# Attention output turned on VectorE in 32 by 32 blocks, and silu made by ScalarE alone

### What is the reference?

```python
expert = argmax(cond_8)                        # one expert for each sequence
up   = x @ W_up[expert].T + b_up               # (8, 256, 256)
gate = x @ W_gate[expert].T + b_gate
c    = (silu(up) * gate) @ W_down[expert].T + b_down
q, k, v = heads(c @ Wq + bq), heads(c @ Wk + bk), heads(c @ Wv + bv)
attn = softmax(q @ k.T / sqrt(8) + alibi)      # heads 0-7 look back, heads 8-15 look ahead
x1   = x + heads_back(attn @ v) @ Wf + bf
P    = (x1 @ W_base.T + b_base + 2 * lora(x1)) @ U1     # folded into one matrix G per sequence
out  = x1 + gelu(P @ V1 + b1) @ U2 @ V2 + b2
```

### What was edited?

PV's result is no longer turned whole by TensorE. VectorE transposes the bank O in 32 by 32 blocks into OT (128 x 512), divides there, and transposes the quotient (128 x 256) in blocks into OnT. The rows of Wf are packed in another order to fit. The copies OS and OnT of ScalarE, the six transposes of TensorE for each sequence and their slots in the PSUM orders are gone; the division moves from unit 3 to unit 1 of the next sequence and the projection from unit 2 of the one after to unit 3 of the next. In the first stage ScalarE applies Silu to up with its bias, where it applied Sigmoid and VectorE multiplied. The late pieces (low_rank, out_project, take_p) are placed anew.

```diff
@@ -64,23 +64,16 @@
     if _m < S_LAST:
         S_ORDER.append(("S", _m + LEAD))
         if _u == 3 and _i >= 1:
-            S_ORDER.append(("turn", _i - 1))
-        if _u == 2 and _i >= 2:
-            S_ORDER.append(("out", _i - 2))
+            S_ORDER.append(("out", _i - 1))
     T_ORDER += [("T", 2 * _m), ("T", 2 * _m + 1)]
     if _u == 2 and _i + 1 < B:
         T_ORDER.append(("max", _i + 1))
-    if _u == 0 and _i >= 2:
-        T_ORDER.append(("on", _i - 2))
 S_AT = {x: n for n, x in enumerate(S_ORDER)}
 T_AT = {x: n for n, x in enumerate(T_ORDER)}
 S_EARLY = LEAD + 1
 
-L_ORDER = [("out", 4), ("P", 0), ("turn", 5), ("P", 1), ("out", 5), ("turn", 6), ("P", 2), ("out", 6), ("turn", 7),
-           ("out", 7), ("P", 3)]
+L_ORDER = [("P", 0), ("P", 1), ("out", 5), ("P", 2), ("out", 6), ("out", 7), ("P", 3)]
...
-            def sigmoid_up(b, p):
+            def silu_of_up(b, p):
                 act.wait_ge(up_done, b + 1)
+                wait(act, hid_done, b - 1)
                 for h in range(HC):
                     cols = slice(h * SEQ, (h + 1) * SEQ)
-                    nc.scalar.activation(sig_up[p][:, cols], up_ps[p][:, cols], ACT.Sigmoid,
-                                         bias=wexp[b][:, BU0 + h:BU0 + h + 1]).then_inc(sig_done, 1)
+                    nc.scalar.activation(silu_up[p][:, cols], up_ps[p][:, cols], ACT.Silu,
+                                         bias=wexp[b][:, BU0 + h:BU0 + h + 1]).then_inc(silu_done, 1)
...
-            def take_o(i):
-
-                act.wait_ge(pv_done, UNITS * (i + 1))
-                wait(act, on_done, i)
-                nc.scalar.activation(OS[:, :], O_ps, ACT.Copy).then_inc(o_taken, 1)
-
-            def take_ont(i):
-                n = T_AT["on", i]
-                act.wait_ge(t_done, n + 1)
-                wait(act, x1_done, i)
-                nc.scalar.activation(OnT[:, :], T_ps[n % 3][:, 0:SEQ], ACT.Copy).then_inc(ont_taken, 1)
...
-            def silu(b, p):
-
-                dve.wait_ge(sig_done, 2 * b + 2)
-                for h in range(HC):
-                    cols = slice(h * SEQ, (h + 1) * SEQ)
-                    nc.vector.scalar_tensor_tensor(out=silu_up[p][:, cols], in0=up_ps[p][:, cols],
-                                                   scalar=wexp[b][:, BU0 + h:BU0 + h + 1], in1=sig_up[p][:, cols],
-                                                   op0=ALU.add, op1=ALU.mult).then_inc(silu_done, 1)
...
-            def normalise(i, ps):
-
-                src = ps.rearrange("p (n u) -> p n u", u=32)
-                rd = rden[:, :].rearrange("p (n a) -> p n a", a=2)
-                nc.vector.reciprocal(rd, src[:, :, 16:32:HD]).then_inc(rden_done, 1)
+            def normalise(i):
+
+
+                dve.wait_ge(pv_done, UNITS * (i + 1))
+                nc.vector.transpose(OT[:, :].rearrange("p (q h u) -> p h q u", h=2, u=32),
+                                    O_ps.rearrange("p (h q u) -> p h q u", h=2, u=32)).then_inc(o_taken, 1)
+                dve.wait_ge(o_taken, i + 1)
+                src = OT[:, :].rearrange("p (n u) -> p n u", u=32)
+                nc.vector.reciprocal(rden[:, :].rearrange("p (n c) -> p n c", c=2), src[:, :, 16:32:HD])\
+                    .then_inc(rden_done, 1)
                 dve.wait_ge(rden_done, i + 1)
-                wait(dve, ont_taken, i)
                 nc.vector.tensor_tensor(
-                    On[:, :, :].rearrange("p t (n a d) -> p (t n) a d", a=2, d=HD),
-                    src[:, :, 0:16].rearrange("p n (a d) -> p n a d", a=2),
-                    rden[:, :].rearrange("p (n a o) -> p n a o", a=2, o=1).broadcast_to([128, 2 * NT * 4, 2, HD]),
+                    On[:, :].rearrange("p (n c d) -> p n c d", c=2, d=HD),
+                    src[:, :, 0:16].rearrange("p n (c d) -> p n c d", c=2),
+                    rden[:, :].rearrange("p (n c o) -> p n c o", c=2, o=1).broadcast_to([128, 2 * NT * 4, 2, HD]),
                     ALU.mult).then_inc(on_done, 1)
+                dve.wait_ge(on_done, i + 1)
+                nc.vector.transpose(OnT[:, :], On[:, :]).then_inc(ont_done, 1)
...
@@ -590,25 +554,20 @@
                 i, u = m // UNITS, m % UNITS
                 if m < S_LAST:
                     reduce_unit(m + LEAD)
-                    if u == 3 and i >= 1:
-                        dve.wait_ge(s_done, S_AT["turn", i - 1] + 1)
-                        normalise(i - 1, s_bank(("turn", i - 1))[:, 0:512])
-                    if u == 2 and i >= 2:
-                        dve.wait_ge(s_done, S_AT["out", i - 2] + 1)
-                        residual(i - 2, s_bank(("out", i - 2))[:, 0:SEQ])
-                elif m == S_LAST + 1:
-                    residual(4, late(("out", 4))[:, 0:SEQ])
+                if u == 1 and i >= 1:
+                    normalise(i - 1)
+                if u == 3 and 1 <= i < 6:
+                    dve.wait_ge(s_done, S_AT["out", i - 1] + 1)
+                    residual(i - 1, s_bank(("out", i - 1))[:, 0:SEQ])
+                if m == S_LAST + 1:
                     take_p(0)
                 elif m == S_LAST + 2:
-                    normalise(5, late(("turn", 5)))
+                    take_p(1)
+                    residual(5, late(("out", 5))[:, 0:SEQ])
                 elif m == S_LAST + 3:
-                    take_p(1)
-                elif m == S_LAST + 6:
-                    residual(5, late(("out", 5))[:, 0:SEQ])
+                    take_p(2)
                 elif m == S_LAST + 7:
-                    normalise(6, late(("turn", 6)))
-                elif m == S_LAST + 8:
-                    take_p(2)
+                    residual(6, late(("out", 6))[:, 0:SEQ])
...
-            residual(6, late(("out", 6))[:, 0:SEQ])
-            normalise(7, late(("turn", 7)))
+            normalise(7)
+            residual(7, late(("out", 7))[:, 0:SEQ])
+            take_p(3)
             take_q(0)
-            residual(7, late(("out", 7))[:, 0:SEQ])
             finish(0)
-            take_p(3)
             for u in range(1, PAIRS):
                 take_q(u)
...
-            def turn_o(i, ps):
-                pe.wait_ge(o_taken, i + 1)
-                for h in range(2):
-                    for t in range(NT):
-                        last = nc.tensor.transpose(ps[:, (2 * t + h) * 128:(2 * t + h + 1) * 128],
-                                                   OS[:, h * SEQ + t * 128:h * SEQ + (t + 1) * 128], A("ident"))
-                return last
-
-            def turn_on(i, ps):
-                pe.wait_ge(on_done, i + 1)
-                for t in range(NT):
-                    last = nc.tensor.transpose(ps[:, t * 128:(t + 1) * 128], On[:, t, :], A("ident"))
-                return last
-
             def out_project(i, ps):
-                pe.wait_ge(ont_taken, i + 1)
+                pe.wait_ge(ont_done, i + 1)
                 return nc.tensor.matmul(ps, A("wf"), OnT[:, :], start=True, stop=True)
...
@@ -973,56 +912,39 @@
                 if u == 1 and i >= 1:
                     pv(i - 1, 3)
                     pv(i - 1, 4)
-                if m < S_LAST:
-                    if u == 3 and i >= 1:
-                        s_free(("turn", i - 1))
-                        turn_o(i - 1, s_bank(("turn", i - 1))[:, 0:512]).then_inc(s_done, 1)
-                    if u == 2 and i >= 2:
-                        s_free(("out", i - 2))
-                        out_project(i - 2, s_bank(("out", i - 2))[:, 0:SEQ]).then_inc(s_done, 1)
+                if u == 3 and 1 <= i < 6:
+                    s_free(("out", i - 1))
+                    out_project(i - 1, s_bank(("out", i - 1))[:, 0:SEQ]).then_inc(s_done, 1)
                 if u == 2 and i + 1 < B:
                     turn_max(i + 1)
-                if u == 0 and i >= 2:
-                    x = ("on", i - 2)
-                    t_free(x)
-                    turn_on(i - 2, T_ps[T_AT[x] % 3]).then_inc(t_done, 1)
                 if m == S_LAST + 1:
-                    out_project(4, late(("out", 4))[:, 0:SEQ]).then_inc(late_done, 1)
                     low_rank(0)
                 if m == S_LAST + 2:
-                    turn_o(5, late(("turn", 5))).then_inc(late_done, 1)
+                    low_rank(1)
+                    out_project(5, late(("out", 5))[:, 0:SEQ]).then_inc(late_done, 1)
                 if m == S_LAST + 3:
-                    low_rank(1)
-                if m == S_LAST + 6:
-                    out_project(5, late(("out", 5))[:, 0:SEQ]).then_inc(late_done, 1)
+                    low_rank(2)
                 if m == S_LAST + 7:
-                    turn_o(6, late(("turn", 6))).then_inc(late_done, 1)
+                    out_project(6, late(("out", 6))[:, 0:SEQ]).then_inc(late_done, 1)
                 if m == S_LAST + 8:
-                    low_rank(2)
                     ff_up(0, 0)
                     ff_up(0, 1)
 
             pv(7, 2)
-            t_read(T_ORDER[T_LAST2])
-            turn_on(6, T_ps[2]).then_inc(last_on, 1)
             pv(7, 3)
```

(56 more changed lines are left out.)

### What does the profiler show before the change?

The page is one execution under the profiler, slowest core; times in us unless marked ns, Lnnn a source line. Parts: engine busy times, 40 slices in busy tenths (PEclk is TensorE's granted clock), DMA queues, the critical chain, the costliest instruction groups (busy, mean ns, idle before and its releaser), DMA issues.

```text
span 151.0 us, 5550 instructions
## 1 busy us (share of the span) xinstructions
PE 132.6 (88%) x2380; PEld 86.7 (57%) x2380; DVE 89.4 (59%) x154; ACT 89.6 (59%) x175; POOL 40.4 (27%) x77
## 2 busy tenths in 40 slices
PE   6879999989886957899899798997999999999770
PEld 2357888667554655667667486674766554342110
DVE  1046644696977698889777887878734141244331
ACT  3034586626383278786858677685876885764500
POOL 8970763664373563010202001020100000000000
PEclk9999999999999999999999999999999999999997
DMA  3999856876720000432507135000000000001111
GB/s 85 319 347 272 321 139 208 211 187 169 176 71 4 7 4 9 118 98 67 149 13 172 50 78 135 9 4 4 4 9 7 0 4 0 0 0 69 74 69 69
DMA packets 15352, 14.09 MB, mean 93 GB/s; under 512 B 1248, under 2 KB 13024, under 8 KB 15200
## 3 DMA queue, kind: packets, MB, share of 16 engines
q1 hardware_dynamic: 14896, 12.75, 29.9%
q10 hardware_dynamic: 432, 0.99, 2.0%
HBM read 6.26 MB, written 1.05 MB: 48 GB/s over the span
## 4 chain that ended last, share of the span: by engine, by line
PE 72%; DVE 17%; DMA 4%; ACT 2%; issue 2%; SPq 1%
PE bank L853 11%; PE pair L750 6%; PE pair L760 5%; PE bank L760 5%; DVE mx L524 5%; PE pair L645 5%; PE bank L664 5%; DVE mx L533 4%; PE pair L938 3%; PE bank L679 3%; PE bank L750 3%; PE bank L959 3%; PE bank L673 3%; PE bank L655 3%; PE bank L949 3%; PE pair L892 3%
## 5 line engine op out<-in xcount | busy, mean ns | idle before, releaser
L418 ACT ACTIVATE PB<-bank 128x512 f32<-128x512 f32 x80 | 43.4, 594 | 16.5 <-PE bank L760 15.7
L750 PE MATMUL pair<-cb 64*64 64x128 bf16 (+1 forms) x192 | 18.9, 246 | 9.3 <-DVE mx L535 3.6
L760 PE MATMUL pair<-stack 62*64 62x64 bf16 (+3 forms) x512 | 25.6, 229 | 0.0
L760 PE MATMUL bank<-stack 64*64 64x64 bf16 (+3 forms) x512 | 25.3, 229 | 0.0
L853 PE MATMUL bank<-PB,vaug 128*32 128x64 f32 (+3 forms) x512 | 24.0, 305 | 0.0
L528 DVE TENSOR_REDUCE mx<-pair 128x4 f32<-128x1024 f32 x16 | 19.6, 1222 | 2.3 <-PE pair L760 2.3
L750 PE MATMUL bank<-cb 64*64 64x128 bf16 (+1 forms) x192 | 19.4, 246 | 0.1
L760 PEld LDWEIGHTS pair<-stack 62*64 62x64 bf16 x512 | 18.9, 106 | 0.0
L760 PEld LDWEIGHTS bank<-stack 64*64 64x64 bf16 x512 | 18.2, 106 | 0.0
L533 DVE TENSOR_REDUCE mx<-pair 128x4 f32<-128x768 f32 x16 | 15.3, 955 | 4.9 <-PE pair L760 4.2
L750 PEld LDWEIGHTS pair<-cb 64*64 64x64 bf16 x192 | 8.8, 105 | 16.3 <-issue 5.4
(11 more groups left out here) (87 smaller groups left out, 215.7 us busy)
## 6 DMA issues: line engine op xcount, KB each, us to landing
stack<-parts SPq DMA_DIRECT2D x48, 128.0 KB, 3.1
wexp<-in_wexp_dram SPq DMA_DIRECT2D x7, 386.5 KB, 5.6
out_dram<-Y SPq DMA_DIRECT2D x4, 256.0 KB, 2.4
xT<-in_xT_dram ACTq DMA_DIRECT2D x2, 256.0 KB, 4.3
stack<-in_qc_dram SPq DMA_DIRECT2D x4, 128.0 KB, 3.5
stack<-in_kc_dram SPq DMA_DIRECT2D x4, 128.0 KB, 3.6
xT<-in_xT_dram SPq DMA_DIRECT2D x1, 512.0 KB, 6.5
pf<-in_pf_dram SPq DMA_DIRECT2D x1, 455.0 KB, 5.4
```

Source lines behind the costliest of these rows:

```text
L418: nc.scalar.activation(PB[kind][1 - k][:, :], T_ps[n % 3], ACT.Exp).then_inc(t_taken, 1)
L750: nc.tensor.matmul(out, C("twice", rows)[:, 64 * c:64 * c + 64], tri.rearrange("p (n s) -> p n s", n=1).broadcast_to([64, 2 * blocks, 64]) ...
L760: return nc.tensor.matmul(ps[64 * c:64 * c + 64, at:at + 64 * w], s[rows, head, x, 64 * block:64 * block + 64], s[rows, head, 1 - x, seen] ...
```

### What were the times without the change?

| what | value |
|---|---|
| time, median of 3 runs | 154.78 us (152.67 to 154.79) |
| profiled execution: its own time, span | 152.84 us, 151.0 us |
| TensorE matmul busy | 132.6 us (88%) |
| TensorE weight loads busy | 86.7 us (57%) |
| VectorE busy | 89.4 us (59%) |
| ScalarE busy | 89.6 us (59%) |
| mean granted clock | 0.995 |
| chain that ended last | TensorE 72%, VectorE 17%, DMA 4%, ScalarE 2% |

### What was predicted before the run?

TensorE was to bound the tail and VectorE the attention loop after the change; first stage 2.0, start 0.3, loop 0 and tail 3.4 gave 5.7 us, from 154.78 to about 149.0, shaded to 148.6 us, between 145.6 and 152.2.

### What happened to the run time?

Change in run time: -3.9%.

The changed kernel takes 147.22 us (median of ten runs, 147.08 to 147.96) against 153.11 us of the kernel before in the same series (152.67 to 154.79). The ratio is 0.9605, with a 95% interval of 0.9567 to 0.9643: 4% faster. The forecast was 148.6 us, in a range from 145.6 to 152.2.

A forecast was written before the change was run, and what follows sets the result against it.

The forecast's parts named there:

- The first stage: First stage from sequence 5: without VectorE's product the reduction starts earlier, three TensorE waits of 0.65 us go, 2.0 us gained.
- The start: Start of the kernel: 0.3 us more gained, as the second expert's weights still arrive late.
- The attention loop: Attention loop: the limit changes from TensorE to VectorE; a sequence takes 9.2 us, against 9.26 us before.
- the two block transposes: Attention loop: VectorE gains a 128x512 transpose out of PSUM, 0.69 us, and a 128x256 one, some 0.35 us.
- The 1.09 us that were to leave TensorE: Attention loop: TensorE loses six transposes for each sequence, 5.2/8 + 3.5/8 = 1.09 us.
- the feared way to no gain: Attention loop: transpose at half a copy's rate, each division 0.8 us more, six sequences give back 5 us: 153.6 us.
- The loop as a whole: Attention loop: gain of 0 us, counted from one round followed on VectorE.
- The tail: From 106 us, TensorE 100% busy: 4.4 us of turns and one projection leave; ScalarE's exps bind in places, 3.4 counted.
- The sum: Whole kernel: 2.0 + 0.3 + 0 + 3.4 = 5.7 us gained, from 154.78 to about 149.0, shaded to 148.6 us.

### Why was the prediction right, and where it was short?

The main cause: the change takes away two things that held TensorE up. In the first stage, VectorE's product of sigmoid and up stood ahead of the reduction that TensorE's next score unit waits for; without it the stretch from the fifth turn to the turned maxima of sequence 1 is 2.14 us shorter (25.93 against 28.07 us). In the tail, where TensorE is the limit, its transposes of the attention output are gone; from the reduction in unit 3 of sequence 5 to the end the execution is 3.1 us shorter (44.0 against 47.1 us), of which 1.5 us came back when eighteen transposes were put back there. Between the two, in the attention loop, VectorE pays for it and becomes the limit, and there the change loses 0.5 us. With ScalarE's Silu alone the kernel took 150.15 us, with the attention output turned on VectorE alone 150.02 us, against 152.6 us of the kernel before beside them.

1. **The first stage: three waits of TensorE for a reduction go, 2.0 us.** Right. It measured 2.14 us, and TensorE's waits there went from 3.5 to 1.4 us. The kernel before with only the order of product and reduction exchanged, and no work removed, took 150.73 us against 152.81 us and had the same shorter stretch (25.98 us). The gain lay in the place of VectorE's product, in front of a reduction that TensorE needed.

2. **The start: 0.3 us.** Somewhat short. The fifth turn begins 0.90 us earlier with the whole change. Half of that isn't the change's: in the profiled executions TensorE's first matmul of up began at 7.04 us before and 6.61 us after, as its weights came. Counted from that matmul, the change gives 0.47 us and silu alone 0.43 us.

3. **The attention loop: the limit passes from TensorE to VectorE, and a sequence takes 9.2 us.** Right: 9.08 us once the loop is under way. Of its terms, the two block transposes, put at 0.69 and 0.35 us, measured 0.71 and 0.45 us. The 1.09 us that were to leave TensorE were too many: the records overlap, and in the chain before, four transposes hold 0.59 us and the other two 0.37 us, together 0.96 us; TensorE's busy time in a sequence fell by 0.54 us (8.42 to 7.88 us). As TensorE wasn't the limit after the change, this did not show in the round. The limit was tested from both sides. Six transposes by TensorE put back for each of five sequences, where the chain runs over VectorE, left the round at 9.08 us. The division taken out, 0.83 us of VectorE's time, brought it to 8.23 us in most sequences and 8.29 us on the mean. VectorE is busy for 8.31 us of the round, and what it waits for in the rest is TensorE's next score unit, so the limit is a round over both, with 6.8 us of it on VectorE.

   A block transpose of four-byte data at half a copy's rate, the feared way to no gain, did not come: it took 711 ns for 128x512, where a copy of that size takes 691 ns. That was out of PSUM; the form with 256 columns, out of SBUF, took 446 ns, 265 ns less for 256 columns less, or 1.04 ns a column. The Trainium skill (Vector Engine (DVE) Microarchitecture Reference, section 3.8, The reshape front-end and per-opcode configuration) states that the transpose sustains one element per cycle and lane; at the 0.96 GHz of the Trainium skill's VectorE: DVE Perf Modes, section Specifications, that is an estimate of 1.04 ns a column, and the trace agrees. The section The three transpose paths of the latter page in the Trainium skill gives 311 ns for a blockwise turn of 128x128 in bf16; no run here has that shape.

4. **The loop as a whole gains nothing.** Off by 0.5 us, from two parts that I hadn't told apart. Four sequences gain 0.60 us (0.43 to 0.70 us in the four kernels with the turned output and the division), and the stretch ahead of them, from the turned maxima of sequence 1 to the reduction in its unit 3, costs 1.13 us (9.91 against 8.78 us, in three kernels with the turned output alike). VectorE's first burst of turn, divide and turn back, 1.95 us, now falls into that stretch, and none of TensorE's transposes left it, as the first of them in the kernel before came behind it, at 67.30 us. Part of the burst fell into VectorE's idle time, about 2 us there before (busy for 6.92 of 8.90 us). This is read from the traces; no run tried it alone. The steady round was read well, and the round in which it begins was taken for one like the others.

5. **The tail: 3.4 us of 4.4 us that leave TensorE.** Nearly: 3.1 us. The 4.4 us were too many for the same reason: three turns of O at 0.59 us, four of the quotient at 0.37 us and a projection at 0.63 us in the chain before make 3.9 us. TensorE, busy for 10.00 and 9.93 us in the first two windows of 10 us before, is at 9.89 and 9.28 us after. The part that doesn't come through was expected in ScalarE's exps. TensorE's listed waits went from 0.8 us to 2.5 us; of the 1.7 us more, 0.7 us are for an exp, 0.8 us for a copy by VectorE near the end and 0.2 us for the last turned quotient. Eighteen transposes put back into the tail of the changed kernel took TensorE 2.1 us, and the tail grew by 1.5 us: that shows about half of the 3.1 us as TensorE's transposes. What the moved projection, the two copies that left ScalarE and the new order of the late pieces gave was not tried apart.

6. **The sum.** 5.7 us was forecast from 154.78 us. The changed kernel is 5.4 to 5.9 us faster, by which of the medians of the kernel before one takes (152.6 or 153.11 us). That the sum fits so well is in part luck: the start gave 0.6 us more than forecast, part of it not the change's, the loop 0.5 us less and the tail 0.3 us less, and these nearly cancel. The 1.4 us between the forecast of 148.6 and the measured 147.22 is mostly the base: the first three runs gave 154.78 us, ten gave 153.11 us. The granted clock of those runs isn't on record. In the 14 later runs of the kernel before that have it, one took 154.7 us, at a mean granted clock of 0.977, and the others 152.5 to 153.03 us, at 0.992 or more; a base taken from two such runs would explain the 154.78 us, but that is not shown.

### What carries over to other kernels?

- When an engine works through its orders in sequence, look first at what stands ahead of the piece that another engine waits for. Exchanging two pieces of work gave 2.1 us here, nearly all of the 2.5 us that removing one of them gave.
- A busy share doesn't tell whether added or removed work counts. Follow the limiting engine once round a period and add up its pieces and its remaining waits: that gave 9.2 us for a loop that measured 9.08. Then look apart at the first round of the loop: the new work can begin in it before any of the old work would have come, and then it costs with nothing saved against it, here 1.13 us.
- Busy times of single records overlap. What a group of matmuls holds in the chain (0.96 us for six transposes here) is what can be won by taking it away, not the sum of its records (1.09 us).
- Two block transposes by VectorE take the place of four steps here (copy by ScalarE, TensorE, TensorE again behind the division, copy by ScalarE), and cost 1.16 us of VectorE for a sequence. The tail, where TensorE is the limit, became 3.1 us shorter with them; the loop, where VectorE has become the limit, lost 0.5 us.

### What was not expected of the hardware?

The profiled execution of the changed kernel took 148.0 us against a median of 147.22 us. Windows of it; length, busy us of PE, PEld, DVE, ACT, POOL, then the granted clock:

```profile
51.00:52.00 1.00, 0.00 (x0) 0.00 (x0) 1.00 (x2) 0.81 (x2) 1.00 (x1) 1.00 0.00 0
52.00:53.00 1.00, 0.77 (x32) 0.72 (x32) 1.00 (x3) 0.20 (x1) 0.86 (x3) 1.00 0.00 0
53.00:54.00 1.00, 0.70 (x45) 0.67 (x44) 1.00 (x2) 0.96 (x3) 1.00 (x2) 1.00 0.00 0
54.00:55.00 1.00, 0.20 (x16) 0.09 (x6) 1.00 (x2) 1.00 (x2) 0.80 (x3) 0.90 0.00 0
55.00:56.00 1.00, 0.91 (x24) 0.85 (x28) 0.61 (x2) 0.38 (x2) 0.00 (x0) 0.50 0.02 8
...
57.00:58.00 1.00, 1.00 (x16) 0.28 (x12) 1.00 (x2) 0.42 (x1) 0.00 (x0) 0.50 0.06 16
58.00:59.00 1.00, 1.00 (x40) 0.91 (x36) 0.37 (x2) 0.49 (x1) 0.00 (x0) 0.90 0.00 0
```

From 51 to 55 us TensorE's matmuls were busy for 1.67 us, and then the granted clock fell from full speed (2.4 GHz) to one half (1.2 GHz) for some three microseconds, at the passage from the first stage to the attention loop. This execution needs 10.67 us from the turned maxima of sequence 1 (55.09 us) to the reduction in its unit 3, while three others with the same attention output and a full clock need 9.91 us: 0.76 us, about what it lies above the median. The changed kernel without the division shows the same fall in its profiled execution (clock 0.50 from 56 to 60 us), which took 144.59 us against a median of 142.85 us. The kernel before had the same low stretch, 1.67 us of matmuls from 54 to 58 us, and kept the full clock; so did the five other kernels that were tried, in the trace of each. So the fall comes in some executions and not in others, and the busy time of those four microseconds alone does not tell in which. The Trainium skill (TensorE: Matmul & The Clock Gate, Part 1) tells of two states of the clock, at 1.2 and 2.4 GHz, set by how busy TensorE has been recently. The trace agrees in the two levels and in the low stretch ahead of the fall.

The timed runs point the same way. Of the changed kernel's 13 executions on record, the two at a mean granted clock of 0.98 took 147.96 and 148.0 us, and the eleven at 0.991 or more took 147.08 to 147.52 us. With six transposes put back in the loop, the two at 0.98 took 148.43 and 148.85 us and the two others 147.53 and 147.62 us. It is not the only cause of scatter: with silu alone one execution took 151.21 us at 0.999, and another 149.84 us at 1.000.
